# Routing of a mixture of experts behind attention: choice of experts for two batches at once on VectorE, and a new order of GpSimd's work

### What does this kernel compute?

```python
h = layernorm(x) * (1 + ca) + sa
x = x + ga * attention(h)                 # softmax(QK' / sqrt(8) + Q rel') V, then Wo
h = layernorm(x) * (1 + cb) + sb
logits = silu(h @ rw1 + rb1) @ rw2 + rb2  # 512 hidden, 8 experts
k_logits, k_index = top_k(logits, 2)
k_prob = softmax(k_logits)
for e in range(8):
    we = sum(where(k_index == e, k_prob, 0))
    out += we * (silu(h @ w1[e] + b1[e]) @ w2[e] + b2[e])
x = x + gb * out
```

### What was edited?

- The experts are chosen on VectorE alone, for two batches at a time (`choose`): all differences of the 8 logits of a token in one tensor, a comparison, a sum that gives each expert its place, and then the masks and counts, in nine linked instructions. `pick`, `keys`, `mask`, `knock_out` and `count` go, and the ranks and slots are worked out for two batches as well.
- `z * tanh` (`mix`) is done by GpSimd for the first 14 batches, and by VectorE for the last two.
- VectorE adds the bias of Q or K in one instruction over 128x512 in place of two over 128x256.
- Routing ends four rounds behind (`LAST` 5 to 4), with the steps of `logits`, `rows`, `turn`, `back` and `rank` moved; both halves of the tanh are taken in steps 6 and 7 of one round.
- In GpSimd's round the indirect stores stand behind the last stack and the split of the expert weights.

```diff
-LAST = 5
+LAST = 4
+LATE = B - 2
 
 START = 7
-M_SLOTS = ((("q23", 1),), (("k01", 1),), (("k23", 1),), (("logits", -3), ("v", 1)),
+M_SLOTS = ((("q23", 1),), (("logits", -3), ("v", 1)), (("k01", 1),), (("k23", 1),),
            (("y", -1), ("nh", 2)), (("u01", -2),), (("u23", -2),), (("q01", 2),))
-X_SLOTS = ((), (), (), (("turn", -2),), (("back", -2),), (("rows", -3),), (("t", -1),), (("rank", -4),))
+X_SLOTS = ((), (), (("rows", -3),), (("turn", -2),), (("back", -2),), (), (("t", -1),), (("rank", -3),))
...
-            jobs = [(name, b + shift) for name, shift in slots[p] if 0 <= b + shift < B]
+            jobs = [(name, b + shift) for name, shift in slots[p]
+                    if 0 <= b + shift < B and (name != "rank" or (b + shift) % 2)]
...
-            def keys(r, n):
-                pool.wait_ge(picked, 4 * r + 2 * n + 1)
-                v = (v1, v2)[n]
-                for k in range(2):
-                    i = pool.tensor_scalar(key[:, k, :], logit[:, k, :], v[:, 2 * r + k:2 * r + k + 1], None,
-                                           ALU.is_equal)
-                then(i)
-                pool.tensor_tensor(key[:], key[:], rep(order[:], 1, 2), ALU.mult).then_inc(keyed, 1)
-
-            def mask(r, n):
-                pool.wait_ge(picked, 4 * r + 2 * n + 2)
-                for k in range(2):
-                    i = pool.tensor_scalar(chosen[:, n, k, :], key[:, k, :], kmax[:, k:k + 1], None, ALU.is_equal)
-                return i
-
-            def knock_out(r):
-                past(pool, slotted, r)
-                then(mask(r, 0))
-                then(pool.tensor_scalar(both[:], chosen[:, 0, :, :], -3e38, None, ALU.mult))
-                pool.tensor_tensor(logit[:], both[:], logit[:], ALU.add).then_inc(keyed, 1)
-
-            def count(r):
-                then(mask(r, 1))
-                then(pool.tensor_tensor(both[:], chosen[:, 0, :, :], chosen[:, 1, :, :], ALU.add))
-                then(pool.tensor_tensor(earlier[:, 2 * r + 1, :], earlier[:, 2 * r, :], both[:, 0, :], ALU.add))
-                pool.tensor_tensor(earlier[:, 2 * r + 2, :], earlier[:, 2 * r + 1, :], both[:, 1, :], ALU.add)\
-                    .then_inc(keyed, 1)
+            def mix(r, half):
+                pool.wait_ge(squashed, 2 * r + half + 1)
+                at = slice(2 * half, 2 * half + 2)
+                pool.tensor_tensor(th[:, at, :], z[:, at, :], th[:, at, :], ALU.mult).then_inc(mix_done, 1)
 
             def fill_rows(r):
                 pool.wait_ge(x_act, so_far(X_DONE, r + 2, 4)[2])
@@ -516,7 +494,7 @@
                                  token[:, :, 2 * r:2 * r + 2]).then_inc(moved, 1)
 
             def send(r):
-                pool.wait_ge(slotted, r + 1)
+                pool.wait_ge(slotted, r // 2 + 1)
...
             for b in range(B + LAST):
                 live = b < B - 1
-                if 0 <= b - 4 < B:
-                    keys(b - 4, 0)
+                if 0 <= b - 3 < LATE:
+                    mix(b - 3, 1)
+                if 0 <= b - 1 < B:
+                    widen(b - 1)
                 if live:
                     if b == 0:
                         pool.wait_ge(job_done, START + 1)
                     else:
                         pool.wait_ge(m_dve, so_far(M_DONE, b - 1, 7)[1])
                     stack(b + 1, (b + 1) % 2, 0)
-                if 0 <= b - 1 < B:
-                    widen(b - 1)
+                if 0 <= b - 2 < B:
+                    normalise_again(b - 2)
                 if live:
                     pool.wait_ge(m_dve, so_far(M_DONE, b, 0)[1])
                     stack(b + 1, (b + 1) % 2, 1)
-                if 0 <= b - 4 < B:
-                    knock_out(b - 4)
-                if 0 <= b - 2 < B:
-                    normalise_again(b - 2)
-                if live:
-                    pool.wait_ge(m_dve, so_far(M_DONE, b, 1)[1])
-                    stack(b + 1, (b + 1) % 2, 2)
                 if b < B - 2:
                     if b == 0:
                         pool.wait_ge(rstd_done, 2)
@@ -555,19 +528,22 @@
                     else:
                         pool.wait_ge(m_full, so_far(M_DONE, b - 1, 4)[0])
                     normalise(b + 2)
-                if 0 <= b - 4 < B:
-                    keys(b - 4, 1)
                 if live:
                     pool.wait_ge(m_dve, so_far(M_DONE, b, 2)[1])
+                    stack(b + 1, (b + 1) % 2, 2)
+                if live:
+                    pool.wait_ge(m_dve, so_far(M_DONE, b, 3)[1])
                     stack(b + 1, (b + 1) % 2, 3)
-                if 0 <= b - 4 < B:
-                    count(b - 4)
-                if 0 <= b - 5 < B:
-                    send(b - 5)
                 if b < B:
                     split_piece(b)
                 if 0 <= b - 2 < B:
                     fill_rows(b - 2)
+                if 0 <= b - 5 < B:
+                    send(b - 5)
+                if b == B + 3:
+                    send(B - 1)
+                if 0 <= b - 2 < LATE:
+                    mix(b - 2, 0)
...
-                if p == 7 and 0 <= b - 2 < B:
-                    squash(b - 2, 0)
-                elif p == 0 and 0 <= b - 3 < B:
-                    squash(b - 3, 1)
+                if p in (6, 7) and 0 <= b - 2 < B:
+                    squash(b - 2, p - 6)
...
-                    for k in range(2):
-                        at = HG * (n // 2) + 2 * (n % 2) + k
-                        i = dve.tensor_scalar(xqk[:, n, k, :], bank[:, S * k:S * k + S], bqk[:, at:at + 1], None,
-                                              ALU.add)
+                    at = HG * (n // 2) + 2 * (n % 2)
+                    i = dve.tensor_tensor(xqk[:, n, :, :], bank[:].rearrange("p (k s) -> p k s", k=2),
+                                          rep(bqk[:, at:at + 2], 2, S), ALU.add)
...
+            def choose(m, n):
+                dve.wait_ge(choice, 9 * m + n)
+                at = slice(4 * m, 4 * m + 4)
+                if n == 0:
+                    dve.wait_ge(x_dve, so_far(X_DONE, 2 * m + 4, 2)[1])
+                    i = dve.tensor_tensor(ahead_of[:], rep(logit[:, at, :], 2, EXP), rep(logit[:, at, :], 3, EXP),
+                                          ALU.subtract)
+                elif n == 1:
+                    i = dve.tensor_tensor(ahead_of[:], ahead_of[:], rep(least[:], 1, 4), ALU.is_ge)
+                elif n == 2:
+                    i = dve.tensor_reduce(place[:], ahead_of[:], AX.X, ALU.add)
+                elif n == 3:
+                    i = dve.tensor_scalar(both[:], place[:], 2.0, None, ALU.is_lt)
+                elif n == 4:
+                    i = dve.tensor_tensor(chosen[:, :, at, :], rep(place[:], 1, 2),
+                                          rep(rep(places[:], 2, 4), 3, EXP), ALU.is_equal)
+                else:
+                    k = n - 5
+                    i = dve.tensor_tensor(earlier[:, 4 * m + k + 1, :], earlier[:, 4 * m + k, :], both[:, k, :],
+                                          ALU.add)
+                i.then_inc(choice, 1)
...
-                route_r, mean_r = b - 4, b - 1
-                routed, meant = 0 <= route_r < B, 0 <= mean_r < B
+                mean_r = b - 1
+                meant = 0 <= mean_r < B
+                chosen_m = (b - 3) // 2 if 0 <= b - 3 < B and (b - 3) % 2 else None
+                slotted_m = (b - 4) // 2 if 0 <= b - 4 < B and (b - 4) % 2 else None
+
+                def link_up(n):
+                    if chosen_m is not None and 3 <= p <= 5:
+                        choose(chosen_m, 3 * (p - 3) + n)
+                    elif slotted_m is not None and p == 0 and n < 2:
+                        slots(slotted_m, n)
+
                 if b < B:
                     maxima(b, p)
-                if routed and p in (0, 4):
-                    pick(route_r, 0 if p == 0 else 3)
                 if meant and p == 7:
                     moments_again(mean_r)
-                if 0 <= b - 5 < B and p == 0:
-                    slots(b - 5, 0)
+                link_up(0)
                 if (b, p) == (0, 0):
                     first("q01", START, 1, psO)
                 at = before(b, p)
@@ -1115,8 +1120,7 @@
                     inverses(b - 1)
                 if meant and p == 7:
                     variance(mean_r)
-                if 0 <= b - 5 < B and p == 1:
-                    slots(b - 5, 1)
+                link_up(1)
                 n = PAIRS * b + p + AHEAD
                 if n < STEPS:
                     past(dve, x_full, so_far(X_DONE, b, p)[0])
@@ -1127,10 +1131,11 @@
                     if name not in BY_ACT:
                         dve.wait_ge(x_full, X_DONE[b, p][0] + 1)
                         take_extra(name, of)
-                if 0 <= b - 3 < B and p < 2:
-                    mix(b - 3, p)
-                if routed and p in (1, 2):
-                    pick(route_r, p)
+                link_up(2)
+                if p == 7 and LATE <= b - 2 < B:
```

(83 more changed lines are left out.)

### What did one profiled run look like?

How to read it: one execution, slowest core, us unless ns; L and a number is a source line. 1 busy time by engine, 2 the same in 40 slices (tenths; PEclk the granted TensorE clock), 3 DMA queues, 4 the chain that set the end, 5 groups by cost and what they waited for, 6 DMA issues and landing times. The chain is left out here.

```text
span 809.2 us, 18250 instructions
## 1 busy us (share of the span) xinstructions
PE 608.3 (75%) x4994; PEld 458.0 (57%) x4994; DVE 588.2 (73%) x2062; ACT 578.2 (71%) x1714; POOL 505.2 (62%) x789
## 2 busy tenths in 40 slices
PE   4578788878878888788888888855129999999330
PEld 3355455656556556565556555632118999989330
DVE  5988899889889899898898898642306666666227
ACT  2159899988888888888888888930018888888251
POOL 2654384585787887877877877567712555555504
PEclk9769999999999999999999999985559999999755
DMA  6889778868687787787777887510167888888083
GB/s 166 246 204 295 240 234 256 251 196 253 183 260 231 217 267 236 221 261 220 234 251 212 246 254 216 165 50 13 51 177 222 270 277 285 265 274 278 26 212 99
DMA packets 189434, 172.28 MB, mean 213 GB/s; under 512 B 18115, under 2 KB 175588, under 8 KB 189334
## 3 DMA queue, kind: packets, MB, share of 16 engines
q1 hardware_dynamic: 183494, 161.75, 66.1%
q0 software_dynamic: 4832, 8.44, 3.0%
q10 hardware_dynamic: 1008, 0.93, 0.4%
HBM read 97.94 MB, written 74.63 MB: 213 GB/s over the span
## 5 line engine op out<-in xcount | busy, mean ns | idle before, releaser
L605 ACT ACTIVATE P<-NS,nmax 128x256 f32<-128x256 f32 x512 | 254.3, 500 | 56.1 <-DVE nmax L1034 49.0
L1034 DVE CUSTOM_DVE_ANT_0 NS<-psS,bias 128x256 f32<-128x256 f32 x512 | 185.2, 416 | 0.9 <-PE psS L785 0.9
L985 DVE COPY stage<-psDist 128x768 f32<-128x768 f32 x125 | 118.3, 947 | 42.7 <-PE psDist L741 13.5
L803 PE MATMUL psT<-ident,P 128*128 128x128 f32 x1024 | 137.5, 277 | 8.7 <-ACT PT L616 7.9
L1293 POOL DMA_INDIRECT results_d<-y,row_u x87 | 86.1, 990 | 88.8 <-ACT y L1312 70.5
L616 ACT ACTIVATE PT<-psT 128x512 f32<-128x512 f32 x256 | 135.7, 581 | 0.1
L803 PEld LDWEIGHTS psT<-ident,P 128*128 128x128 f32 x1024 | 117.0, 143 | 29.5 <-issue 13.3
L785 PE MATMUL psS<-Kst,Qst 32*128 32x256 f32 x512 | 65.4, 334 | 50.4 <-DVE nmax L1034 50.3
L1410 DVE TENSOR_TENSOR FL<-F,FH 128x384 fp32r<-128x384 f32 x116 | 61.8, 554 | 52.5 <-ACT FH L1326 52.4
L605 ACT ACTIVATION_READ_ACCUMULATOR P<-NS,nmax 128x1 f32 x512 | 96.9, 189 | 0.0
L785 PEld LDWEIGHTS psS<-Kst,Qst 32*128 32x128 f32 x512 | 38.7, 187 | 78.0 <-DVE nmax L1034 70.0
(11 more groups left out here) (231 smaller groups left out, 1367.0 us busy)
## 6 DMA issues: line engine op xcount, KB each, us to landing
dist_d<-stage SPq DMA_DIRECT2D x128, 384.0 KB, 3.6
bias<-dist_d SPq DMA_DIRECT2D x256, 192.0 KB, 3.2
wUp<-pairs_d SPq DMA_DIRECT2D x29, 512.0 KB, 4.6
wDown<-pairs_d SPq DMA_DIRECT2D x29, 512.0 KB, 5.0
pairs_d<-pair SPq DMA_DIRECT2D x16, 512.0 KB, 3.2
x<-slots_d SPq DMA_DIRECT2D x29, 193.5 KB
raw<-in_L_ffn_w_dram SPq DMA_DIRECT2D x16, 256.0 KB, 4.0
y<-results_d SPq DMA_DIRECT2D x16, 256.0 KB, 4.9
```

Source lines behind the costliest of these rows:

```text
L605: act.activation(P[:, p % 2, h, q, :], NS[:, p % 2, h, q, :], ACT.Exp, scale=-1.0, bias=nmax[:, p % 2, k:k + 1], accum_out=lsum[:, b % 2, ...
L803: mm = pe.transpose(psT[:, h, S * k + 128 * q:S * k + 128 * q + 128], P[:, p % 2, h, q, 128 * k:128 * k + 128], ident[:])
L985: dve.tensor_copy(stage[:, p % STAGES, :, :, :], bank[:, :, 0:2 * RW].rearrange("p h (q c) -> p h q c", q=2)).then_inc(dist_out, 1)
L1034: dve.tensor_tensor_reduce(NS[:, p % 2, h, q, :], psS[:, h, S * q:S * q + S], bias[:, p, h, q, :], 1.0, 3e38, ALU.add, ALU.min, nmax[:, p ...
```

### How fast was the old version?

| | before |
|---|---|
| time, median of 3 runs (lowest to highest) | 813.03 us (810.63 to 813.3) |
| profiled execution, time | 810.99 us |
| profiled execution, span of the core | 809.2 us |
| granted TensorE clock, mean | 0.91 |
| TensorE busy | 608.3 us (75%) |
| VectorE busy | 588.2 us (73%) |
| ScalarE busy | 578.2 us (71%) |
| GpSimd busy | 505.2 us (62%) |

### What happened to the run time?

Run time went down by 4.1%.

The changed kernel takes 778.5 us (median of 4 runs, 777.34 to 780.31) against 812.76 us (median of 4, 810.63 to 813.3): ratio 0.9585, 95% interval 0.9557 to 0.9613. It is faster by 34 us, of which the profiled executions show 31.6 us.

A forecast was written before the change was run, and what follows sets the result against it. VectorE was taken to come nearest to pacing the attention rounds, and one chain to bound routing alone. 813 us less 16 for the rounds less 10 for routing alone gave 787 us, between 773 and 801.

The forecast's parts named there:

- VectorE sets the pace of the rounds: Rounds with attention: VectorE comes nearest to setting their length, waiting little; about 3 us less of its time a round.
- The half: Rounds with attention: TensorE and ScalarE nearly as full, so 1.0 to 1.5 us less in each of 14 rounds, 14 to 21 us.
- The round of 30 us: Rounds with attention: length read as about 30 us, from 8 rounds in 240 us.
- The products: Rounds with attention: two products of 0.73 us each leave VectorE per round; GpSimd gets two of 1.28 us.
- The single addition in place of two: Rounds with attention: VectorE saves four times the difference between two bias additions of 0.47 us and one of 0.68.
- The choice on VectorE: Rounds with attention: nine linked instructions add 1.2 us a round; four picks of 0.16 us and 0.9 us of waiting go.
- GpSimd is no new limit: GpSimd's rounds: gets two products, loses 4.2 us busy and over 3 us of waiting; no new delay expected.
- Routing alone: Stretch from 528 us to the last store at 590.66: one chain where all savings count, 10 us less.
- The last part: Routing alone, last logits to end of last store: about 15.5 us in place of 21.7, so 6 us less.
- The step that failed: Routing alone, up to the last logits: about 4 us earlier, as GpSimd reaches the last normalisation without keys in front.
- The experts: After routing alone: what follows the last store keeps its length.
- The strongest way to a slower kernel: Rounds: GpSimd paces, products hold back widening and first stack; 1.2 us more in 15 rounds, about 822 us; slower: chance 0.06.

### Why was the prediction right, and where its terms were off?

**The main cause.** The kernel went from 812.76 to 778.5 us for two reasons, one for each stretch. In the 15 rounds with attention, 19.6 us less, it is that the products z * tanh left VectorE, which sets the pace in the steps where they stood, for a GpSimd without the choice of experts. With the product put back on VectorE the steady rounds in the middle of the kernel (measured from one reciprocal of the row sums to the next) went from 29.72 to 31.44 us, against 31.39 us before the change: the whole gain. All 15 rounds then took 461.2 us, against 455.0 before and 435.4 after.

By itself the move brings nothing: in the old kernel, with only the product moved, the steady rounds took 31.32 us and the time was 814.81 us. There, in the fourth of a round's eight steps (step 3), VectorE's copy of the distances waited 1.08 us for TensorE, against 0.76 before, and TensorE for GpSimd's normalisation of a finished batch. And VectorE's cast of the slots, now beside a product on GpSimd, took 1.16 in place of 0.15 us. In the changed kernel no engine waits for GpSimd in the steady rounds. With the fifteen instructions of the old choice put back on GpSimd as mere load, still no engine waited for it, but the steady rounds took 30.84 us on average: 0.55 of the 1.67 us were left, and by the rows the rest went into instructions of VectorE that were held up. So the product pays on GpSimd with the choice off it. How much of that is the choice's own time and how much the new order of GpSimd's work, no run separates.

In the stretch with routing alone, 14.6 us less, it is that GpSimd, which does the last normalisations and all the indirect stores, no longer has the choice in between: with its old instructions put back as mere load this stretch went from 48.1 to 58.4 us, against 62.7 before. The other 4.3 us go with the waits for VectorE's picks, the new order, the new steps of TensorE's jobs and the one round less, which were not taken apart.

**VectorE sets the pace of the rounds.** Right, but not as a sum. The prediction took all that VectorE saves in a round, 3 us, and counted half, because TensorE and ScalarE are nearly as full. That gave 1.0 to 1.5 us a round, 14 to 21 us in all, and the measured 19.6 us lie in it. This was partly luck: a steady round became 1.67 us shorter, more than foretold, and the other five rounds 0.5 us on average. The half was not the mechanism. VectorE's time counts nearly in full in some steps and not at all in others: two sums of 0.69 us in steps 5 and 6, added to the changed kernel, left the steady rounds at 29.30 and 30.12 us, while products in steps 7 and 0 cost 1.72 us a round. Nor did VectorE wait little before, as the prediction had it: 3.9 us of a steady round, 1.2 of them for GpSimd's keys of the choice and 0.8 in step 3, where GpSimd's normalisation held TensorE. The round of 30 us was too short too, since the stretch from 300 to 540 us reaches 12 us into the routing alone; steady rounds took 31.39 us.

**The terms of that sum.** The products were put at 1.47 us a round; put back, they cost 1.72 us, since there one of them waits for GpSimd's instruction and takes up to 1.29 us. The single addition in place of two was put at four times 0.26 us, about 1 us, of which half should arrive. It brought 0.19 us a round in the old kernel and 0.28 us in the new one. This term was mis-sized twice: the pair of additions overlaps and takes 0.87 us, not two times 0.47, and all four stand ahead of step 3, where VectorE waits for TensorE: 0.76 us before, 0.95 us with this one change made in the old kernel. The choice on VectorE, taken as 1.2 us a round against picks and waits of 1.5 us, with the new order came to a loss of 0.3 us a round: with product and additions back on VectorE most steady rounds were 31.73 us on average against 31.39. Part of it is a hold-up that the prediction left out: two of the choice's additions over 128x8 take 1.33 us together beside an instruction of GpSimd, where a single one takes 0.16 us.

**GpSimd is no new limit.** Right for the kernel as changed: its steady rounds hold about 4 us of waits of GpSimd, for the tanh, the row sums and the projections. But it isn't free of charge. When the instructions of the old choice came back on it as load, 4.0 us a round, the rounds grew by 0.72 us without the choice and 1.53 us with it, as GpSimd's large instructions then ran into VectorE's. The Trainium skill says of this, in "GPSIMD Engine Reference", section 1 (Specifications), that GpSimd shares its SBUF interfaces with VectorE, with contention for VectorE instructions that have two SBUF inputs or run in a two-port mode. The trace agrees for two SBUF inputs: the subtraction of two SBUF views went from 0.42 to 1.19 us, while the additions from PSUM kept their 0.68 us throughout. The comparison, from 0.18 to 0.94 us, and the cast, from 0.11 to 0.92 us, have one SBUF input; whether they run in a two-port mode, no trace shows.

**Routing alone.** Predicted 10 us less, measured 14.6 us. The prediction split it at the last logits, 4 us ahead of them and 6 us behind. The stretch in three parts, from the last reciprocal to the start of the last normalisation, to the last logits, and to the end of the last store:

| us | before | after | with the old choice as load on GpSimd |
|---|---|---|---|
| to the last normalisation | 21.2 | 15.8 | 19.9 |
| to the last logits | 19.8 | 17.3 | 15.8 |
| to the end of the last store | 21.7 | 15.1 | 22.7 |
| sum | 62.7 | 48.1 | 58.4 |

The last part was right, 6.6 us against 6. The step that failed is the first one, 8.0 us in place of 4. The prediction counted only the keys in front of the last normalisation, and left out that they stand in front of the last but one as well: GpSimd began that one 4.9 us behind the last reciprocal before and 3.2 us after, and from it to the last one it took 16.3 us before and 12.6 us after. The load alone brings back 4.1 us of the first part and 7.6 of the last; the 2.5 us of the middle part don't come back with it, as that part is even shorter, 15.8 us. The new steps of TensorE's jobs may be the cause, which was not tested by itself.

**The rest.** The experts took 1.0 us less, as foretold nearly nothing. The start took 3.6 us more, which the prediction left out; it goes with the granted clock of that stretch and differs from kernel to kernel, from 72.2 to 76.6 us. The strongest way to a slower kernel, a GpSimd that holds back widening and stacks, didn't come about: after the change VectorE's reciprocals release GpSimd's widening, not the reverse.

### What carries over to other kernels?

In a loop of unequal steps, ask of each step who waits for whom, and move work out of the steps in which the busiest engine waits for nobody; the same work in another step may be free. To take work off the engine that sets the pace, first make room on the one that is to have it: in the steady rounds the product's move alone brings 0.07 us, and the choice with the new order, without product and additions, loses 0.3 us, but all together bring 1.67 us. Then look at what stands beside the moved work on the other engine, as an instruction can get longer there without a wait being shown. The price of a product on GpSimd, 1.28 us against 0.69 us on VectorE, is no argument against it where GpSimd has room. The Trainium skill, "GPSIMD Engine Reference", section 4.1 (Engine selection), advises VectorE for such products because GpSimd is about two times slower; this trace agrees with the factor (1.9), and still the slower engine was the better place.

### What did the runs show of the hardware?

An instruction of VectorE that reads SBUF, even one over 128x8, can last until a running instruction of GpSimd is over: 0.92 us in place of 0.11 for a cast, 0.94 in place of 0.18 for a comparison. Not every one does: a sum over a scratch tile of 128x512 in SBUF took its 0.68 us within an instruction of GpSimd of 1.29 us, in the changed kernel with two such sums added to VectorE's steps 5 and 6. In the view by groups such a hold-up looks like a longer mean, with no idle time and no releaser, and no wait is listed for it. And single rounds are a finer measure here than the whole: eight steady rounds of one execution of the kernel before agreed to 0.03 us, while whole executions of it differed by 2.7 us within one comparison.
